# A fifth output bank, one bank each for the gate sums and the turned update, and bo added to x by ScalarE

## The chip, the cores and the metric

The kernel runs on one Trainium2 chip, on all 8 of its cores at once. Every core runs the same program on its own share of the data and the cores do not exchange anything. The metric is the device time in microseconds of the slowest core.

## The reference

The input is x of 1 x 512 x 512 x 128 values in float32, with four 128 x 128 weight matrices and their biases:

```
a = x @ Wa + ba
b = x @ Wb + bb
g = sigmoid(x @ Wg + bg)
update[i, k, c] = sum over j of a[j, i, c] * b[j, k, c]
update = (g * update) @ Wo + bo
y = x + update
out = (y - mean(y)) * rsqrt(var(y) + 1e-5) * gamma + beta      (over the last axis)
```

All biases and gamma and beta are drawn at random, so that none of them may be left out.

## The kernel before, in words

Each core computes 128 x 256 of the 512 x 512 positions. It works in three stages.

**Projections** (0 to about 566 us in the profile). x is loaded in pieces, TensorE multiplies each by Wa or Wb (L469), VectorE adds the bias while it moves the products out of PSUM (L626, L636), 48 of the 128 channels stay in SBUF and 80 are spilled to HBM. Beside it the products of the resident channels are formed.

**Channel products** (to about 768 us). The spilled channels come back through a ring of five buffers, and TensorE forms update for each channel (L492). ScalarE and VectorE copy it out of PSUM into u_all.

**The finish** (from about 768 us to the end), which is where the change lies. The 128 x 256 positions of a core are 64 steps of 512 positions, four tiles of 128 each; four steps are a chunk, and two steps are a batch. For one step s the following is done. The letters are used from here on.

- G, the gate sums: TensorE multiplies the transposed x of the step by Wg into a bank of PSUM, ps_g (L504, `gate_product`). ScalarE takes the sigmoid into SBUF (L588, `sigmoid`).
- T, the turn: TensorE transposes four tiles of u_all into ps_t (L512, `turn`). VectorE multiplies it by the gate into `gated` (L692, `gating`).
- R, the residual: TensorE transposes the four tiles of x back into a bank of ps_o (L524, `residual`), which starts the sum of that bank.
- O, the output: TensorE adds bo to the bank by one matmul of three rows in bfloat16 (L529), since bo is there split into three bfloat16 parts that VectorE makes in a chain of ten instructions beside the channel products; then it adds gated @ Wo in four matmuls (L534, `output`).
- VectorE takes the statistics of the four tiles of the bank (L698, L703), and for each batch of two steps the scale and the shift in a chain of 11 instructions on 8 values per partition (L720 to L775), which are laid between the statistics of the two steps after it. The intermediate values of that chain are in the tile `small`.
- N, the normalising: ScalarE reads the bank and writes scale * y + shift into o_t (L602, `normalise`), four instructions.
- POOL multiplies half a chunk by gamma (L856) and adds beta (L858), SyncE stores a chunk. For the last chunk VectorE does both (L834, L837).

Each engine goes through a list that is written out by hand, and waits on semaphores. `AHEAD = 2` is how far G and T run ahead of O, `NORM_LAG = 4` is how far N runs behind on ScalarE. The orders per iteration s are:

```
TensorE: R(s), T(s+2), O(s), G(s+2)
ScalarE: N(s-4), sigmoid(s+2)
VectorE: statistics(s), gating(s+2), rest of statistics(s)
```

Before R(s) TensorE waits `normed` for N(s - BANKS), since R(s) overwrites the bank that N(s - BANKS) reads; with 4 banks that is N(s-4). ps_g and ps_t have two banks each, so that G(s) waits for sigmoid(s-2) and T(s) for gating(s-2). The eight banks of PSUM are thus 2 + 2 + 4. A chunk of x is reloaded (`reload`) once O of the chunk's last step is done, 12 steps before its use.

## Time and profile before

| | us |
|---|---|
| median of 3 runs | 1252.72 |
| lowest and highest run | 1235.84, 1253.03 |
| the profiled execution, its time | 1237.32 |
| its span (core 7, the slowest) | 1235.5 |
| spans of the 8 cores | 1212.5 to 1235.5 |
| mean granted TensorE clock of core 7 | 0.826 |
| busy time of TensorE, VectorE, ScalarE, POOL | 987.5, 548.3, 220.1, 255.1 |

The span is the time from the first to the last instruction of the core. Busy times are over the whole span. In the finish, the last 468 us, the page shows TensorE busy six to seven tenths, VectorE and POOL three tenths and ScalarE two tenths of each slice, with the DMA engines at one to two tenths. The granted clock is the share of TensorE's full clock that the throttle let through.

### The profile page before, as it was taken

The page shows a single profiled execution, that of the slowest core. Times are in us where ns is not written, and L with a number is a line of the kernel's source. Part 1 is how long each engine was busy: PE and PEld are TensorE (multiplying, and loading weights), DVE is VectorE, ACT ScalarE, POOL GpSimd, SP SyncE. Part 2 cuts the span into 40 slices and gives each one's busy share as a digit, 9 for nine tenths or more (in the row PEclk, how much of TensorE's full clock was granted, in tenths as well). Part 3 has the DMA queues.
Part 4 walks back from the last instruction along what each step waited for, and adds up shares of the span by engine and source line. Part 5 has one row for each costly group of instructions (what it writes and reads, how often), then busy time and mean ns, then how long its engine had stood idle before and what let it go on. Part 6 is the DMA issues. An engine that isn't in the chain of part 4 may idle for free.

```text
span 1235.5 us, 14065 instructions; the slowest of 8 cores (1212.5 to 1235.5 us)
## 1 busy us (share of the span) xinstructions
PE 987.5 (80%) x5456; PEld 854.2 (69%) x5456; DVE 548.3 (44%) x1516; ACT 220.1 (18%) x572; POOL 255.1 (21%) x227
## 2 busy tenths in 40 slices
PE   6678799987978698989998898777776677776774
PEld 6678789987878688988988887544444444444443
DVE  3445695558744496557100000433333333333335
ACT  0000340005100150000000001222223222223223
POOL 0000480008200291000000000133333333333333
PEclk9888788898987678779999999877777777677776
DMA  8999849997799957999999999122222222122001
GB/s 243 305 279 283 269 152 291 290 300 240 239 240 264 303 177 222 289 291 267 331 337 342 341 341 326 36 69 69 68 69 68 69 68 68 69 71 100 35 34 68
DMA packets 85896, 244.71 MB, mean 198 GB/s; under 512 B 3523, under 2 KB 65990, under 8 KB 66502
## 3 DMA queue, kind: packets, MB, share of 16 engines
q1 hardware_dynamic: 84816, 243.41, 63.2%
q8 instruction: 44, 0.72, 0.2%
q10 hardware_dynamic: 1014, 0.40, 0.2%
q14 instruction: 22, 0.18, 0.1%
HBM read 164.10 MB, written 79.69 MB: 197 GB/s over the span
## 4 chain that ended last, share of the span: by engine, by line
PE 49%; DMA 27%; DVE 12%; ACT 8%; issue 3%; SPq 0%; ACTq 0%; DVEq 0%
DMA ab_scratch<-stage 17%; PE low_banks L469 15%; PE high_banks L534 9%; DMA ring<-ab_scratch 9%; ACT o_t L602 7%; PE low_banks L504 6%; PE high_banks L524 4%; PE low_banks L512 4%; DVE low L168 3%; PE high_banks L492 3%; PE high_banks L529 2%; PE low_banks L492 2%; DVE resident L626 2%; DVE stage L626 2%; DVE u_all L210 2%
## 5 line engine op out<-in xcount | busy, mean ns | idle before, releaser
L469 PE MATMUL low_banks<-w_ab,x_piece 128*128 128x128 f32 x3072 | 411.8, 304 | 64.8 <-DVE stage L636 29.1
L469 PEld LDWEIGHTS low_banks<-w_ab,x_piece 128*128 128x128 f32 x3072 | 405.9, 219 | 68.7 <-issue 68.7
L626 DVE TENSOR_TENSOR resident<-low_banks,bias_ab 128x384 f32<-128x384 f32 x192 | 106.6, 555 | 208.4 <-PE low_banks L469 130.9
L856 POOL TENSOR_TENSOR o_t<-o_t,gamma_b 128x1024 f32<-128x1024 f32 x30 | 71.2, 2372 | 609.5 <-ACT o_t L602 609.5
L168 POOL TENSOR_TENSOR low<-resident,high 128x320 fp32r<-128x320 f32 (+2 forms) x160 | 112.8, 741 | 354.4 <-ACT high L162 354.4
L698 DVE BATCH_NORM_STATS2 stats<-high_banks 128x6 f32<-128x128 f32 x256 | 71.5, 291 | 248.9 <-PE high_banks L534 248.9
L524 PEld LDWEIGHTS high_banks<-ident,x_t 128*128 128x128 f32 x256 | 32.3, 160 | 198.6 <-ACT o_t L602 197.0
L524 PE MATMUL high_banks<-ident,x_t 128*128 128x128 f32 x256 | 50.8, 331 | 128.8 <-ACT o_t L602 128.8
L162 ACT ACTIVATE high<-resident 128x320 fp32r<-128x320 f32 (+1 forms) x240 | 73.3, 383 | 384.2 <-DVE stage L626 332.2
L534 PEld LDWEIGHTS high_banks<-w_o,gated 128*128 128x128 f32 x512 | 106.2, 307 | 24.7 <-issue 24.7
L534 PE MATMUL high_banks<-w_o,gated 128*128 128x128 f32 x512 | 122.8, 416 | 0.0
L626 DVE TENSOR_TENSOR stage<-low_banks,bias_ab 128x640 f32<-128x640 f32 x128 | 104.2, 814 | 0.0
L588 ACT ACTIVATE gate<-low_banks,bias_g 128x512 f32<-128x512 f32 x64 | 44.0, 689 | 317.9 <-PE low_banks L504 317.9
L602 ACT ACTIVATE o_t<-high_banks,shift,scale 128x128 f32<-128x128 f32 x256 | 96.1, 465 | 7.4 <-DVE shift L775 7.4
L492 PE MATMUL high_banks<-ring 128*128 128x256 f32 x320 | 82.9, 417 | 10.3 <-DMA ring<-ab_scratch 10.3
L504 PE MATMUL low_banks<-x_t,w_g 128*128 128x512 f32 x128 | 90.4, 800 | 0.0
L492 PEld LDWEIGHTS high_banks<-ring 128*128 128x128 f32 x320 | 78.4, 335 | 14.8 <-DMA ring<-ab_scratch 14.0
L492 PE MATMUL low_banks<-ring 128*128 128x256 f32 x320 | 82.1, 412 | 6.6 <-DMA ring<-ab_scratch 6.5
L492 PEld LDWEIGHTS low_banks<-ring 128*128 128x128 f32 x320 | 77.8, 335 | 10.8 <-DMA ring<-ab_scratch 10.8
L858 POOL TENSOR_TENSOR o_t<-o_t,beta_b 128x1024 f32<-128x1024 f32 x30 | 70.3, 2345 | 2.4
L190 PE MATMUL high_banks<-low,high 128*128 128x256 f32 x144 | 49.2, 342 | 22.8 <-DVE low L168 22.7
L168 DVE TENSOR_TENSOR low<-resident,high 128x320 fp32r<-128x320 f32 (+1 forms) x80 | 57.4, 772 | 13.9 <-DMA ab_scratch<-stage 13.9
(48 smaller groups left out, 699.2 us busy)
## 6 DMA issues: line engine op xcount, KB each, us to landing
x_piece<-in_x_cols SPq DMA_DIRECT2D x80, 1024.0 KB, 9.8
ab_scratch<-stage SPq DMA_DIRECT2D x48, 1280.0 KB, 12.5
ring<-ab_scratch SPq DMA_DIRECT2D x40, 1536.0 KB, 19.1
x_t<-in_x_tokens SPq DMA_DIRECT2D x16, 1024.0 KB, 6.6
out_dram<-o_t SPq DMA_DIRECT2D x15, 1024.0 KB, 8.0
out_dram<-o_t SPq DMA_DIRECT2D x4, 256.0 KB, 2.0
bias_ab<-in_L_conv_ba ACTq DMA_DIRECT2D x1, 64.0 KB, 3.3
w_ab<-in_L_conv_Wa SPq DMA_DIRECT2D x1, 64.0 KB, 2.4
```

The costliest lines, as they stand in the source:

```text
L162: last = self.nc.scalar.activation(self.halves(self.high, n)[:, blocks, :], source, ACT.Copy)
L168: last = instructions.tensor_tensor(self.halves(self.low, n)[:, blocks, :], source, self.halves(self.high, n)[:, blocks, :].bitcast(F32), ...
L469: last = nc.tensor.matmul(c.ps_ab[:, step % PSUM_SLOTS, i, :], c.x_piece[:, piece % X_SLOTS, part * STEP_COLS + i, :], c.w_ab[:, P:2 * P] ...
L492: last = nc.tensor.matmul(banks[:, n, :].rearrange("p (b i) -> p b i", i=BLOCK), a_rows, b_rows, start=tile == 0 and n % 2 == 0, stop=tile ...
L504: nc.tensor.matmul(c.ps_g[:, step % 2, :], c.w_g[:, :], c.x_t[slot][:, sub, :], start=True, stop=True).then_inc(gate_sums, 1)
L524: nc.tensor.matmul(c.ps_o[:, step % BANKS, t, :], c.x_t[slot][:, sub, t * P:(t + 1) * P], c.ident[:, :], is_transpose=True, start=t == 0, ...
L534: last = nc.tensor.matmul(c.ps_o[:, bank, t, :], c.gated[step % GATED_SLOTS][:, t * P:(t + 1) * P], c.w_o[:, :], start=False, stop=True, s ...
L602: last = nc.scalar.activation(o_step(step)[:, t, :], c.ps_o[:, step % BANKS, t, :], ACT.Identity, scale=c.scale[:, batch % 2, 2, i:i + 1], ...
L626: return nc.vector.tensor_tensor(out, products_of, bias, ALU.add)
L698: nc.vector.bn_stats(c.stats[:, step // BATCH % 2, step % BATCH * TILES + t, :], c.ps_o[:, step % BANKS, t, :]).then_inc(measured, 1)
L856: nc.gpsimd.tensor_tensor(tiles, tiles, by_row(c.gamma_b, rows), ALU.mult).then_inc(scaled, 1)
L858: nc.gpsimd.tensor_tensor(tiles, tiles, by_row(c.beta_b, rows), ALU.add).then_inc(finished, 1)
```

## The change

The change touches the finish and what prepares it.

- ps_o has five banks instead of four (`BANKS = 5`), ps_g and ps_t have one each, and the eighth bank holds `small`, which was in SBUF. `scale`, `factor`, `shift` and `stats` stay in SBUF.
- G(s) therefore waits for sigmoid(s-1) and T(s) for gating(s-1). R(s) waits for N(s-5).
- T(s+2) is issued after G(s+2) at the end of the iteration, instead of between R(s) and O(s).
- The matmul of bo is gone, and so are the ten instructions of VectorE that split bo, and a small load. ScalarE now adds bo to the x of the step in SBUF, in place, behind the sigmoid of the same step (one ACTIVATE of 128 x 512, called X below), and R(s) waits for it (`biased`). In the transposed x the channels are the partitions, so that bo is one value for each partition. The load of bo in that form comes at the start of the kernel, behind that of bg, and the first VectorE instruction waits for four loads instead of three.
- All PSUM is one tensor, which the profile will name banks.

```diff
-BANKS = 4
+BANKS = 5
...
-        self.ones3 = sb("ones3", [3, P], BF16)
-        self.bo_split = sb("bo_split", [3, P], BF16)
-        u_at = nc.sbuf_base
-        sb("arena", [P, (U_BYTES + REST_BYTES) // 4])
+        self.bias_o = sb("bias_o", [P, 1])
+        u_at = (nc.sbuf_base + 31) // 32 * 32
+        sb("arena", [P, (U_BYTES + REST_BYTES) // 4 + 8])
...
-        self.small = at("small", small + 2 * BATCH_TILES * 6 * 4, [P, 2, 6, BATCH_TILES])
...
-        self.ps_g = low_banks[:, 0:2, :]
-        self.ps_t = low_banks[:, 2:4, :]
-        self.ps_o = high_banks[:, :, :].rearrange("p b (t c) -> p b t c", t=TILES)
...
+        self.small = banks[:, 0, 0:12 * BATCH_TILES].rearrange("p (s n i) -> p s n i", s=2, n=6)
+        self.ps_g = banks[:, 1, :]
+        self.ps_t = banks[:, 2, :]
+        self.ps_o = banks[:, 3:8, :].rearrange("p b (t c) -> p b t c", t=TILES)
...
                 if sub == 0:
                     pe.wait_ge(x_in[slot], 16 * (step // SUBS // CHUNK_SLOTS + 1))
-                if step >= 2:
-
-                    pe.wait_ge(gates, step - 1)
-                nc.tensor.matmul(c.ps_g[:, step % 2, :], c.w_g[:, :], c.x_t[slot][:, sub, :],
+                if step >= 1:
+
+                    pe.wait_ge(gates, step)
+                nc.tensor.matmul(c.ps_g, c.w_g[:, :], c.x_t[slot][:, sub, :],
                                  start=True, stop=True).then_inc(gate_sums, 1)
 
             def turn(step):
 
-                if step >= 2:
-                    pe.wait_ge(gateds, step - 1)
+                if step >= 1:
+
+                    pe.wait_ge(gateds, step)
                 for t in range(TILES):
-                    last = nc.tensor.matmul(c.ps_t[:, step % 2, t * P:(t + 1) * P], c.u_all[:, :, step * TILES + t],
+                    last = nc.tensor.matmul(c.ps_t[:, t * P:(t + 1) * P], c.u_all[:, :, step * TILES + t],
                                             c.ident[:, :], is_transpose=True, start=t == 0, stop=True,
                                             skip_group_check=True)
                 last.then_inc(turned, 1)
 
             def residual(step):
                 slot, sub = place(step)
+                pe.wait_ge(biased, step + 1)
                 if step >= BANKS:
 
                     pe.wait_ge(normed, step - (BANKS - 1))
...
 
             def output(step):
                 bank = step % BANKS
-                nc.tensor.matmul(c.ps_o[:, bank], c.ones3[:, :],
-                                 c.bo_split[:, :].unsqueeze(1).to_broadcast([3, TILES, P]),
-                                 start=False, stop=False, skip_group_check=True)
                 pe.wait_ge(gateds, step + 1)
                 for t in range(TILES):
                     last = nc.tensor.matmul(c.ps_o[:, bank, t, :], c.gated[step % GATED_SLOTS][:, t * P:(t + 1) * P],
...
-            pe.wait_ge(bo_chain, BO_CHAIN)
             for step in range(STEPS):
                 residual(step)
-                if step + AHEAD < STEPS:
-                    turn(step + AHEAD)
                 output(step)
                 if step + AHEAD < STEPS:
                     gate_product(step + AHEAD)
+                    turn(step + AHEAD)
...
+            act.dma_start(c.bias_o[:, :], bo[:, None]).then_inc(bias_in, 16)
...
-            stored_tiles(act, ROW_TILES)
-            act.dma_start(c.bo_rest[:, :], bo[None, :].to_broadcast([3, P])).then_inc(bo_in, 16)
...
-            act.wait_ge(bias_in, 16 * 3)
+            act.wait_ge(bias_in, 16 * 4)
...
             def sigmoid(step):
                 act.wait_ge(gate_sums, step + 1)
                 if step >= 2:
 
                     act.wait_ge(gateds, step - 1)
-                nc.scalar.activation(c.gate[step % 2][:, :], c.ps_g[:, step % 2, :], ACT.Sigmoid,
+                nc.scalar.activation(c.gate[step % 2][:, :], c.ps_g, ACT.Sigmoid,
                                      bias=c.bias_g[:, 0:1]).then_inc(gates, 1)
+                slot, sub = place(step)
+                nc.scalar.activation(c.x_t[slot][:, sub, :], c.x_t[slot][:, sub, :], ACT.Identity,
+                                     bias=c.bias_o[:, 0:1]).then_inc(biased, 1)
...
-            dve.wait_ge(identity_ready, 1)
-            dve.wait_ge(bo_in, 16)
-            for i in range(3):
-                nc.vector.tensor_copy(c.bo_part[:, i, :], c.bo_rest[:, :]).then_inc(bo_chain, 1)
-                dve.wait_ge(bo_chain, 3 * i + 1)
-                nc.vector.tensor_tensor(c.bo_rest[:, :], c.bo_rest[:, :], c.bo_part[:, i, :],
-                                        ALU.subtract).then_inc(bo_chain, 1)
-                if i == 0:
-                    nc.vector.tensor_scalar(c.bo_sum[:, :], c.bo_part[:, 0, :], c.ident[0:3, 0:1], None,
-                                            ALU.mult).then_inc(bo_chain, 1)
-                else:
-                    nc.vector.scalar_tensor_tensor(c.bo_sum[:, :], c.bo_part[:, i, :], c.ident[0:3, i:i + 1],
-                                                   c.bo_sum[:, :], ALU.mult, ALU.add).then_inc(bo_chain, 1)
-                dve.wait_ge(bo_chain, 3 * i + 3)
-            nc.vector.tensor_copy(c.bo_split[:, :], c.bo_sum[:, :]).then_inc(bo_chain, 1)
...
-                nc.vector.tensor_tensor(c.gated[step % GATED_SLOTS][:, :], c.ps_t[:, step % 2, :],
+                nc.vector.tensor_tensor(c.gated[step % GATED_SLOTS][:, :], c.ps_t,
                                         c.gate[step % 2][:, :], ALU.mult).then_inc(gateds, 1)
```

TensorE, one iteration of the middle of the finish before the change (names that begin with x_t are buffers of transposed x, w_g and w_o the weights, ident the identity; what stands in brackets is the semaphore that the row waits for):

```order
L524 MATMUL high_banks<-ident,x_t_66 128x128 [waits normed]
L524 MATMUL high_banks<-ident,x_t_66 128x128 x3
L512 MATMUL low_banks<-ident,u_all 128x128 [waits gateds]
L512 MATMUL low_banks<-ident,u_all 128x128 x3
L529 MATMUL high_banks<-bo_split,ones 128x512
L534 MATMUL high_banks<-w_o,gated_73 128x128 [waits gateds]
L534 MATMUL high_banks<-w_o,gated_73 128x128 x3
L504 MATMUL low_banks<-x_t_67,w_g 128x512 [waits gates,x_in2]
L524 MATMUL high_banks<-ident,x_t_66 128x128 [waits normed]
L524 MATMUL high_banks<-ident,x_t_66 128x128 x3
```

and with the change:

```order
L517 MATMUL banks<-ident,x_t_64 128x128 [waits normed,biased]
L517 MATMUL banks<-ident,x_t_64 128x128 x3
L524 MATMUL banks<-w_o,gated_72 128x128 [waits gateds]
L524 MATMUL banks<-w_o,gated_72 128x128 x3
L495 MATMUL banks<-x_t_64,w_g 128x512 [waits gates]
L504 MATMUL banks<-ident,u_all 128x128 [waits gateds]
L504 MATMUL banks<-ident,u_all 128x128 x3
L517 MATMUL banks<-ident,x_t_64 128x128 [waits normed,biased]
L517 MATMUL banks<-ident,x_t_64 128x128 x3
```

The matmul of bo (L529) is gone, the row that waited for normed now waits for biased too, O follows R directly, and the turn stands behind the gate sums. The lines L524, L512, L534 and L504 of before are L517, L504, L524 and L495 of the changed kernel.

ScalarE, the same place before (gate is the sigmoid's result, o_t the normalised output):

```order
L588 ACTIVATE gate_76<-low_banks,bias_g 128x512 [waits gateds,gate_sums]
L602 ACTIVATE o_t_69<-high_banks,shift,scale 128x128 x4
L588 ACTIVATE gate_77<-low_banks,bias_g 128x512 [waits gateds,gate_sums]
L602 ACTIVATE o_t_69<-high_banks,shift,scale 128x128 [waits shifts]
L602 ACTIVATE o_t_69<-high_banks,shift,scale 128x128 x3
```

and with the change:

```order
L574 ACTIVATE gate_73<-banks,bias_g 128x512 [waits gateds,gate_sums]
L577 ACTIVATE x_t_65<-x_t_65,bias_o 128x512
L591 ACTIVATE o_t_67<-banks,shift,scale 128x128 x4
L574 ACTIVATE gate_74<-banks,bias_g 128x512 [waits gateds,gate_sums]
L577 ACTIVATE x_t_65<-x_t_65,bias_o 128x512
L591 ACTIVATE o_t_68<-banks,shift,scale 128x128 [waits out_stored2,shifts]
```

Each sigmoid has the addition to x_t behind it, which waits for nothing of its own. The order of normalising and sigmoid is as it was.

## Rows read from the trace of the kernel before

**Rows 1.** Busy time by stretch, 50 us of the finish: stretch, engines, clock, DMA.

```profile
core 7: us, PE busy (x) PEld busy (x) DVE busy (x) ACT busy (x) POOL busy (x), PEclk, DMA share, GB/s
900.00:950.00 50.00, 34.72 (x128) 22.60 (x128) 18.36 (x99) 14.64 (x35) 17.09 (x8) 0.74 0.28 84
```

**Rows 2.** Chain that ended last, one turn: start, us, engine and tile.

```profile
961.46 1.72 PE low_banks L504 x2
963.18 0.02 issue
...
963.79 1.52 ACT o_t L602 x4
965.30 0.04 issue
965.35 0.66 PE high_banks L524 x4
```

**Rows 3.** Waits of the finish: who waited for whom, us, times, longest.

```profile
PE high_banks L524 <- ACT o_t L602: 128.8, 59, 2.2
```

**Rows 4.** Timeline, early in the finish: start, busy us, engine, what, [idle before].

```profile
775.68 0.60 PE L524 MATMUL high_banks<-ident,x_t 128*128 128x128 f32 x4
...
776.81 0.38 PE L529 MATMUL high_banks<-bo_split,ones 3*128 3x512 bf16 x1
...
777.12 1.16 PE L534 MATMUL high_banks<-w_o,gated 128*128 128x128 f32 x8
...
778.12 1.02 PE L504 MATMUL low_banks<-x_t,w_g 128*128 128x512 f32 x2
...
778.98 0.60 PE L524 MATMUL high_banks<-ident,x_t 128*128 128x128 f32 x4
...
779.18 0.72 ACT L588 ACTIVATE gate<-low_banks,bias_g 128x512 f32<-128x512 f32 x1 [2.60 <-PE low_banks L504]
```

**Rows 5.** Timeline of TensorE, a step later in the finish.

```profile
949.69 1.11 PE L524 MATMUL high_banks<-ident,x_t 128*128 128x128 f32 x4 [2.18 <-ACT o_t L602]
...
951.59 0.60 PE L529 MATMUL high_banks<-bo_split,ones 3*128 3x512 bf16 x1
952.12 2.08 PE L534 MATMUL high_banks<-w_o,gated 128*128 128x128 f32 x8
953.99 1.91 PE L504 MATMUL low_banks<-x_t,w_g 128*128 128x512 f32 x2
```

**Rows 6.** Busy time by stretch, four short stretches, for the clock (columns as in Rows 1).

```profile
532.00:534.00 2.00, 2.00 (x17) 2.00 (x16) 0.72 (x1) 0.00 (x0) 0.00 (x0) 0.81 0.96 189
...
552.00:555.00 3.00, 3.00 (x16) 3.00 (x15) 0.34 (x1) 0.00 (x0) 0.00 (x0) 0.50 0.95 375
...
580.00:620.00 40.00, 40.00 (x173) 39.15 (x172) 11.38 (x22) 2.05 (x2) 0.00 (x0) 1.00 1.00 326
...
783.00:785.00 2.00, 2.00 (x14) 1.54 (x13) 1.48 (x10) 0.16 (x1) 0.00 (x0) 1.00 0.00 0
```

**Rows 7.** Groups of ScalarE by shape: count, busy us, mean ns, idle before.

```profile
L162 ACT ACTIVATE high<-resident 128x384 fp32r<-128x384 f32 x48 | 21.6, 516 | 115.3 <-DVE stage L626 97.9 <-PE high_banks L191 16.8
L578 ACT ACTIVATE u_all<-high_banks 128x1024 f32<-128x1024 f32 x5 | 5.1, 1025 | 88.0 <-PE high_banks L492 88.0
```

**Rows 8.** Timelines of POOL and VectorE, the same moment.

```profile
958.11 2.39 POOL L856 TENSOR_TENSOR o_t<-o_t,gamma_b 128x1024 f32<-128x1024 f32 x1 [10.72 <-ACT o_t L602]
960.58 2.34 POOL L858 TENSOR_TENSOR o_t<-o_t,beta_b 128x1024 f32<-128x1024 f32 x1
...
961.71 1.23 DVE L763 SCALAR_TENSOR_TENSOR small<-small,scale 128x8 f32<-128x8 f32 x1
```

**Rows 9.** Timeline, start of the finish.

```profile
768.72 1.88 PE L504 MATMUL low_banks<-x_t,w_g 128*128 128x512 f32 x4
...
771.26 1.27 ACT L588 ACTIVATE gate<-low_banks,bias_g 128x512 f32<-128x512 f32 x2
...
771.58 0.60 PE L524 MATMUL high_banks<-ident,x_t 128*128 128x128 f32 x4
```

**Rows 10.** Timeline, end of the finish: the last residual, and a stall of VectorE.

```profile
1219.44 1.06 PE L524 MATMUL high_banks<-ident,x_t 128*128 128x128 f32 x4
...
1219.90 2.32 DVE L720 TENSOR_SCALAR small<-small 128x8 f32<-128x8 f32 x1
```

More of the change, by code:

```diff
@@ L71 @@
 CHAIN = 10
-BO_CHAIN = 10
 NORM_LAG = 4
@@ L83 @@
 RING_AT = [CUTS_AT, 4096, 16384, 28672, 40960]
-BO_AT = 53248
 X_T_AT = [69632, 57344, 4096, 16384]
@@ L252, in __init__ @@
         self.ring = [at(f"ring{n}", rest + offset, [P, AB_BLOCKS, GROUP, BLOCK]) for n, offset in enumerate(RING_AT)]
-        self.bo_rest = at("bo_rest", rest + BO_AT, [3, P])
-        self.bo_sum = at("bo_sum", rest + BO_AT + P * 4, [3, P])
-        self.bo_part = at("bo_part", rest + BO_AT + 2 * P * 4, [3, 3, P], BF16)
         self.x_t = [at(f"x_t{n}", rest + offset, [P, SUBS, N]) for n, offset in enumerate(X_T_AT)]
@@ L261, in __init__ @@
         self.stats = at("stats", small, [P, 2, BATCH_TILES, 6])
-        self.small = at("small", small + 2 * BATCH_TILES * 6 * 4, [P, 2, 6, BATCH_TILES])
-        self.scale = at("scale", small + 4 * BATCH_TILES * 6 * 4, [P, 2, 3, BATCH_TILES])
-        self.factor = at("factor", small + 5 * BATCH_TILES * 6 * 4, [P, 2, BATCH_TILES])
-        self.shift = at("shift", small + 5 * BATCH_TILES * 6 * 4 + 2 * BATCH_TILES * 4, [P, 2, BATCH_TILES])
-        ps = lambda name, shape: ctx.enter_context(nc.psum_tensor(name, shape, F32))
-        low_banks = ps("low_banks", [P, 4, N])
-        high_banks = ps("high_banks", [P, 4, N])
-        self.ps_ab = low_banks[:, :, :].rearrange("p (s h) (i c) -> p s (h i) c", h=2, c=P)
-        self.ps_early = high_banks[:, :, :].rearrange("p b (n k) -> p b n k", n=2)
-        self.ps_u = [banks[:, :, :].rearrange("p b (n k) -> p (b n) k", n=2) for banks in (low_banks, high_banks)]
-        self.ps_g = low_banks[:, 0:2, :]
-        self.ps_t = low_banks[:, 2:4, :]
-        self.ps_o = high_banks[:, :, :].rearrange("p b (t c) -> p b t c", t=TILES)
+        self.scale = at("scale", small + 2 * BATCH_TILES * 6 * 4, [P, 2, 3, BATCH_TILES])
+        self.factor = at("factor", small + 3 * BATCH_TILES * 6 * 4, [P, 2, BATCH_TILES])
+        self.shift = at("shift", small + 3 * BATCH_TILES * 6 * 4 + 2 * BATCH_TILES * 4, [P, 2, BATCH_TILES])
+        banks = ctx.enter_context(nc.psum_tensor("banks", [P, 8, N], F32))
+        self.ps_ab = banks[:, 0:4, :].rearrange("p (s h) (i c) -> p s (h i) c", h=2, c=P)
+        self.ps_early = banks[:, 4:8, :].rearrange("p b (n k) -> p b n k", n=2)
+        self.ps_u = [banks[:, first:first + 4, :].rearrange("p b (n k) -> p (b n) k", n=2) for first in (0, 4)]
+        self.small = banks[:, 0, 0:12 * BATCH_TILES].rearrange("p (s n i) -> p s n i", s=2, n=6)
+        self.ps_g = banks[:, 1, :]
+        self.ps_t = banks[:, 2, :]
+        self.ps_o = banks[:, 3:8, :].rearrange("p b (t c) -> p b t c", t=TILES)
 def build(nc, x_cols, x_tokens, Wa, ba, Wb, bb, Wg, bg, Wo, bo, gamma, beta, out):
@@ L320, in build @@
         u_out_dve = sem("u_out_dve")
-        bo_in = sem("bo_in")
-        bo_chain = sem("bo_chain")
+        biased = sem("biased")
         x_in = [sem(f"x_in{s}") for s in range(CHUNK_SLOTS)]
@@ L618, in _ @@
         def _(dve):
-            dve.wait_ge(bias_in, 16 * 3)
+            dve.wait_ge(bias_in, 16 * 4)
             def add_bias(out, slot, first, count, is_b):
@@ L842, in _ @@
             nc.gpsimd.memset(c.ident[:, :], 0.0).then_inc(setup, 1)
-            nc.gpsimd.memset(c.ones3[:, :], 1.0).then_inc(setup, 1)
-            pool.wait_ge(setup, 2)
+            pool.wait_ge(setup, 1)
             nc.gpsimd.affine_select(out=c.ident[:, :], in_=c.ident[:, :], compare_op=ALU.not_equal, fill=1.0,
```

## The prediction

> **What bounds the kernel now.** I read the page first, for the stage: the change leaves the projections and the channel products as they are, apart from a small load, so only the finish from 768 us on can move. Then the busy times of 50 us of it [rows 1]. Nobody is busy throughout: TensorE 34.7 us of 50, VectorE 18.4, POOL 17.1, ScalarE 14.6, the DMA engines at a share of 0.28, the granted clock 0.74. Such a stage is held by a circle of waits. The chain of waits shows it [rows 2]: G ends, ScalarE starts its sigmoid 0.02 us later, then normalises for 1.52 us, and only then TensorE starts the next R. The reader is to see in these rows that 2.18 us pass between G and R, and in the waits that this happens 59 times, 128.8 us in all [rows 3]. The reason is in the lists. R(s) waits for N(s-4), which stands on ScalarE behind sigmoid(s+1), which waits for G(s+1), the last thing TensorE did. The fourth step back is always behind the newest gate.
>
> From R(0) at 771.58 [rows 9] to R(63) at 1219.44 [rows 10] are 447.9 us, 7.11 us for each of 63 steps. Early in the finish, while four banks were still free, the same step took 3.30 us, from R at 775.68 to R at 778.98 [rows 4], at a clock of 1.00 [rows 6]. Later a step is longer for two reasons: the 2.18 us, and a clock that is low for part of the step. With the low clock, R to G start takes 4.30 us [rows 5] where the early step has 2.44 [rows 4].
>
> **The fifth bank.** R(s) will wait for N(s-5), which stands ahead of sigmoid(s+1) on ScalarE. So it depends on the G of one iteration earlier, and the circle opens by one step of TensorE. To see that the wait is really gone, follow one step of 2.99 us (below) from the start of R(s) at 0: O(s) starts at about 0.44 and G(s+2) at 1.44. A sigmoid starts 1.06 us after its G does [rows 4], at 2.50, and N starts 0.61 behind the end of G, or about 0.6 after the sigmoid's start [rows 2], now with X between: X begins at 3.1 and ends at 3.7, N(s-3) runs from 3.7 to 5.2. R(s+2), which needs it, starts at 5.98. 0.8 us are left. N of an even step also needs the shift of its batch, which VectorE has about 1.2 us after O of the step three later, at 2.8 on the same scale in the iteration ahead of its use, while ScalarE comes to that N at 3.7. So R waits for nobody.
>
> **What TensorE itself needs.** A step at full clock without the matmul of bo: R and T 1.13 (775.68 to 776.81), O 1.00 (777.12 to 778.12), G 0.86 (778.12 to 778.98) [rows 4], together 2.99 us; the matmul of bo was the remaining 0.31. The order is a new one, O's weights now follow R directly, and R waits for one semaphore more; I add 0.06 for that and take 3.05. 63 steps are 192.2 us. Against 447.9 that is **-255.7 us**.
>
> **Cover for the rest.** In 50 us there are 7.03 steps now, so [rows 1] give a step of 2.61 us for VectorE, 2.08 for ScalarE and 2.43 for POOL, all below 3.05. To ScalarE comes X. No row has that shape from SBUF: the nearest are 128 x 384 at 516 ns below and 128 x 1024 at 1025 ns above [rows 7]. Between them it is nearer the first, and on a straight line 0.64 us; I take 0.63. ScalarE then needs 2.7 us of 3.05. VectorE waits in each step for T, which now ends later than the sigmoid's gate did, but its gating(s+2) can start at about 3.3 and O(s+2) wants it at 6.4. POOL's two instructions take 4.8 us [rows 8] of 6.1 for two steps. In the same rows a VectorE instruction of the batch chain, on 8 values, takes 1.23 us while POOL runs. At the end one of them takes 2.32 [rows 10]. Whether `small` in PSUM ends these stalls no row shows. If it doesn't, the worst is one such stall of up to 2.3 us in two steps of 6.1, on top of VectorE's 2.6 a step, which would take its slack; if it does, VectorE has more. I take the middle, nothing, as its 2.6 contain some stalls already. What reading 8 values from PSUM costs instead is bounded by nothing and by the same 0.15 us again, 1.6 us for 11 of them in two steps; alone that is covered too.
>
> The Trainium skill (SBUF — State Buffer, Who interferes with whom) says that POOL and VectorE take turns at a pair of SBUF ports, which VectorE needs for two SBUF inputs or a 2-port mode, for a whole instruction. By that rule the stalls end with `small` in PSUM and the sum stays as it is; the 1.23 and 2.32 us agree with such a lock.
>
> The DMA needs twice its rate, from 84 GB/s [rows 1]; the channel products moved 326 [rows 6], and a chunk of x has 12 steps, 36 us, to arrive. Costed at nothing: the chain of ten for bo, hidden beside the channel products, and the extra load at the start, between 0 and 0.5 us.
>
> **Single banks.** G(s+2) waits for sigmoid(s+1), T(s+2) for gating(s+1). On the scale above they ended at 0.2 and 1.0 of the step, G starts at 1.44 and T at 2.30. They bite only at the start, where nothing is ahead. There two Gs took 1.88 us from 768.72 [rows 9]. Now G(0) ends at 769.7, sigmoid(0) can't begin before 771.26, since ScalarE loads its table first, and ends near 771.95; then G(1), T(0), gating(0) of about 0.7 and T(1) follow in turn, 0.86 + 0.7 + 0.7 + 0.7. R(0) starts at 774.9 to 775.3 instead of 771.58: **+3.5 us**. TensorE idles more than 2 us there. After an idle stretch the rows have a clock of 0.50, three us long, in the projections [rows 6]. One step at half clock is 1.90 + 1.87 [rows 5] + 1.72 [rows 2] = 5.49 instead of 2.99: **+2.5 us**.
>
> **The end.** From R(63) to the end of the span are 16.1 us. The last step at full clock and without bo saves about 1.5, the stall of 2.32 goes too [rows 10], some of it into other waits: **-3 us**.
>
> **Sum**: 1237.3 (the profiled execution) - 255.7 + 3.5 + 2.5 - 3 = **984.6 us**. That execution is 15.4 us faster than the median shown, and it lies near the fastest of the runs. How much of that spread is in the first 768 us, which stay, the rows don't tell; I add half of it and predict 992 us, 970 to 1010 in this case.
>
> **The clock as a rival.** TensorE's clock in the finish is not sure to be 1.00. In the projections, where TensorE is busy without a gap, rows stand at 0.81; in 40 gapless us of the channel products at 1.00 [rows 6]. Which of the two a dense finish is like, the trace can't say, as it was dense for five steps only, at 1.00. From 5.49 us at half clock and 2.99 at full, a step is 0.49 + 2.50 / clock, at 0.81 thus 3.58, with the 0.06 3.64 us: 63 x 0.59 = 37 us more, **1029 us**. I give it 0.2.
>
> The Trainium skill (TensorE: Matmul & The Clock Gate, Part 1: The HAM clock gate) says that a die on which a third core starts dense matmuls is held at 13/16 of its clock as long as the load lasts. By that rule the finish would end at the 1029 us of this rival; the 0.81 of the projections agrees with it, the 1.00 of the channel products, on all 8 cores busy, does not.
>
> **Another engine bounds.** If X costs the upper bound of 1.02 us, ScalarE needs 1.52 + 0.6 + 1.02 and the gaps of its waits, some 3.3 us. TensorE then idles a little in every step and the clock can drop for part of it, as it does now. A period between 3.4 and 4.4, say 3.9, gives 63 x 0.85 = 54 us more, **1046 us**. Against it speaks the 0.8 us of slack. I give it 0.13.
>
> **Still in a circle (the other side).** The change might not take R off the newest gate: if the R that is issued finds the N it waits for behind sigmoid and X as before, because the batch's shift comes late or the lag is short by one, then X has been put into the circle. At the mixed clock that is 7.11 - 0.4 + 0.63 = 7.34 us a step, 14.5 + 3.5 us more: **1255 us**, within 2%; 0.02. But the idle time of TensorE grows from 2.18 to 2.81, and if that keeps the clock at half, the circle is 5.49 + 0.61 + 1.52 + 0.63 + 0.1 = 8.35 us, 63 x 1.24 = 78 us more with the start, **1319 us**, slower. It decides as soon as the idle time holds the clock down for whole steps. I give it 0.03. The lists speak against both.
>
> **How the numbers follow.** Full clock 0.62, clock at 0.81 0.2, another engine 0.13, the circle 0.05. The likeliest gives 992 us. The range of 970 to 1050 takes in the first two cases and half of the third. A measurement can tell about 2% here. The first three cases are all more than 15% faster: faster 0.95, same 0.02, slower 0.03.
>
> **What would show it.** In the finish R should wait for N no more, and TensorE be busy nine tenths or more at a clock near 1.00, with 3.0 to 3.1 us from one R to the next. X should be 0.6 to 0.65 us. ScalarE should be at nine tenths, and its wait for G short. L763's successor should take 0.15 us beside POOL. R(0) should start near 775 us. I am wrong in the clock if the rows show 0.81 in a dense finish; wrong in the cover if ScalarE or VectorE has no idle time left while TensorE has; wrong in the main step if R still waits for N in each step.

## The result and the profile after

| | before | after |
|---|---|---|
| median, us | 1244.28 (4 runs) | 975.0 (4 runs) |
| lowest and highest | 1229.79, 1253.03 | 969.68, 983.71 |
| profiled execution, span | 1237.32, 1235.5 | 969.68, 967.8 |
| mean granted clock of the slowest core | 0.826 | 0.911 |
| TensorE busy, us (share) | 987.5 (80%) | 825.9 (85%) |
| ScalarE busy, us | 220.1 | 258.9 |

The ratio is 0.792, with a 95% interval of 0.781 to 0.802. In a second measurement, of five rounds, it was 0.786 (0.783 to 0.789). A ratio compares only the executions in which no die of the chip showed a lower clock than the other, while the medians are over all executions, so that the two need not agree. The prediction was 992 us, 970 to 1050; one of the four executions, the profiled one, lies just below that range.

First the busy times of 50 us of the finish with the change, which answer to [rows 1]. The columns are the stretch, the five engines with their instruction counts, the clock and the DMA engines.

```profile
core 5: us, PE busy (x) PEld busy (x) DVE busy (x) ACT busy (x) POOL busy (x), PEclk, DMA share, GB/s
850.00:900.00 50.00, 50.00 (x333) 41.98 (x332) 41.88 (x265) 49.34 (x111) 43.53 (x19) 1.00 0.50 190
```

TensorE has no idle time left, at a clock of 1.00; it was 34.7 us at 0.74. ScalarE is at 49.3 of 50, though, and VectorE and POOL at more than four fifths. Four engines are now close together. On all 8 cores TensorE stood at 50.00 and the clock at 1.00 in this stretch.

The chain that ended last, one turn, which answers to [rows 2]: start, length, engine and tile.

```profile
860.53 0.44 PE banks L517 x4
860.97 0.89 PE banks L524 x8
861.86 0.86 PE banks L495 x2
862.72 0.55 PE banks L504 x4
863.27 0.44 PE banks L517 x4
```

No other engine is in it. R takes 0.44, O 0.89, G 0.86 and T 0.55 us, together 2.74, where [rows 2] had ScalarE between G and R. The waits of the finish from 770 to 955 us, which answer to [rows 3] (who waited for whom, us in total, times, longest):

```profile
DVE gated L665 <- ACT gate L574: 25.4, 62, 0.8
...
ACT gate L574 <- PE banks L495: 8.1, 5, 3.1
...
PE banks L517 <- ACT o_t L591: 1.0, 1, 1.0
```

R's 59 waits are one wait. ScalarE waited 317.9 us for G in the kernel before (the idle time ahead of its L588) and waits 8.1 now, nearly all at the start. The instructions in question, by group from 780 to 940 us (count, busy us, mean ns, idle before):

```profile
L577 ACT ACTIVATE x_t<-x_t,bias_o 128x512 f32<-128x512 f32 x58 | 41.3, 712 | 0.0
...
L736 DVE SCALAR_TENSOR_TENSOR banks<-banks,scale 128x8 f32<-128x8 f32 x28 | 4.4, 157 | 0.0
```

and two lines over the whole kernel, with minimum, median and maximum in ns, and the first and the last start in us:

```profile
L736 DVE SCALAR_TENSOR_TENSOR banks<-banks,scale x32: 155/157/174, 791.1 to 958.1; 128x8 f32<-128x8 f32 x32
...
L517 PE MATMUL banks<-ident,x_t x256: 272/273/299, 780.9 to 953.6; 128*128 128x128 f32 x128
```

L736 is the L763 of [rows 8], which took 1.23 us beside POOL; it never takes more than 0.174 now. The last row gives the length of the finish, from the first matmul of R(0) to the fourth of R(63). The start:

```profile
774.42 1.02 PE L495 MATMUL banks<-x_t,w_g 128*128 128x512 f32 x2
...
775.66 1.28 ACT L574 ACT_TABLE_LOAD   x1
776.96 0.69 ACT L574 ACTIVATE gate<-banks,bias_g 128x512 f32<-128x512 f32 x1
...
777.70 1.13 PE L495 MATMUL banks<-x_t,w_g 128*128 128x512 f32 x2 [2.26 <-ACT gate L574]
...
780.22 0.85 PE L504 MATMUL banks<-ident,u_all 128*128 128x128 f32 x4 [0.85 <-DVE gated L665]
...
780.91 0.60 PE L517 MATMUL banks<-ident,x_t 128*128 128x128 f32 x4
```

From the first G to R(0) are 6.5 us, against 2.9 in [rows 9]. G(1) waits for sigmoid(0), T(1) for gating(0).

**Where the 267.6 us between the two profiled executions went.** R(0) to R(63) was 447.9 us and is 172.4 (the last matmul row less 0.3 for R's own four): -275.5. The start is 3.6 longer, the stretch from R(63) to the end 14.5 us instead of 16.1: -1.6. The finish begins 5.7 us later on this core (774.4 instead of 768.7), in stages that the change leaves alone: from 580 to 700 us its granted clock was 0.81 to 0.83, where the core of the kernel before had 1.00. The sum is -267.8.

### The profile page after: what moved, and what is told of

The parts are those of the page before. It is cut to its first block, busy times and chain, and to the rows that moved or that the text cites. A ratio compares the mean times of both kernels' runs of the same rounds, so it can differ in the third digit from the quotient of the medians.

```text
span 967.8 us, 14047 instructions; the slowest of 8 cores (947.6 to 967.8 us)
## 1 busy us (share of the span) xinstructions
PE 825.9 (85%) x5392; PEld 774.3 (80%) x5392; DVE 523.3 (54%) x1506; ACT 258.9 (27%) x636; POOL 256.2 (26%) x226
## 4 chain that ended last, share of the span: by engine, by line
PE 53%; DMA 30%; DVE 15%; ACT 1%; issue 1%; SPq 0%; DVEq 0%
DMA ab_scratch<-stage 23%; PE banks L460 18%; PE banks L483 12%; DMA ring<-ab_scratch 6%; PE banks L524 6%; PE banks L495 6%; DVE low L166 5%; PE banks L504 4%; PE banks L517 3%; PE banks L198 3%; DVE resident L615 3%; DVE u_all L208 2%; DVE stage L615 2%; DMA x_piece<-in_x_cols 1%; DVE stage L625 1%; DVE u_all L206 1%
## 5 line engine op out<-in xcount | busy, mean ns | idle before, releaser
L460 PE MATMUL banks<-w_ab,x_piece 128*128 128x128 f32 x3072 | 391.4, 293 | 84.5 <-DVE stage L625 41.3
L460 PEld LDWEIGHTS banks<-w_ab,x_piece 128*128 128x128 f32 x3072 | 385.3, 209 | 88.8 <-issue 88.5
L615 DVE TENSOR_TENSOR resident<-banks,bias_ab 128x384 f32<-128x384 f32 x192 | 106.5, 555 | 213.3 <-PE banks L460 124.9
L483 PE MATMUL banks<-ring 128*128 128x256 f32 x640 | 169.4, 431 | 10.1 <-DMA ring<-ab_scratch 10.1
L483 PEld LDWEIGHTS banks<-ring 128*128 128x128 f32 x640 | 164.0, 323 | 15.5 <-DMA ring<-ab_scratch 14.3
L615 DVE TENSOR_TENSOR stage<-banks,bias_ab 128x640 f32<-128x640 f32 x128 | 104.1, 813 | 0.0
L591 ACT ACTIVATE o_t<-banks,shift,scale 128x128 f32<-128x128 f32 x256 | 95.8, 461 | 1.3 <-DVE shift L748 1.2
L671 DVE BATCH_NORM_STATS2 stats<-banks 128x6 f32<-128x128 f32 x256 | 70.3, 290 | 4.5 <-PE banks L524 1.0
L504 PEld LDWEIGHTS banks<-ident,u_all 128*128 128x128 f32 x256 | 47.3, 240 | 29.1 <-issue 27.8
L524 PE MATMUL banks<-w_o,gated 128*128 128x128 f32 x512 | 67.6, 275 | 0.0
L495 PE MATMUL banks<-x_t,w_g 128*128 128x512 f32 x128 | 65.6, 594 | 2.3 <-ACT gate L574 2.3
L524 PEld LDWEIGHTS banks<-w_o,gated 128*128 128x128 f32 x512 | 62.2, 192 | 0.0
```

The lines of the kernel that those rows point to most:

```text
L460: last = nc.tensor.matmul(c.ps_ab[:, step % PSUM_SLOTS, i, :], c.x_piece[:, piece % X_SLOTS, part * STEP_COLS + i, :], c.w_ab[:, P:2 * P] ...
L483: last = nc.tensor.matmul(banks[:, n, :].rearrange("p (b i) -> p b i", i=BLOCK), a_rows, b_rows, start=tile == 0 and n % 2 == 0, stop=tile ...
L495: nc.tensor.matmul(c.ps_g, c.w_g[:, :], c.x_t[slot][:, sub, :], start=True, stop=True).then_inc(gate_sums, 1)
L504: last = nc.tensor.matmul(c.ps_t[:, t * P:(t + 1) * P], c.u_all[:, :, step * TILES + t], c.ident[:, :], is_transpose=True, start=t == 0, s ...
L524: last = nc.tensor.matmul(c.ps_o[:, bank, t, :], c.gated[step % GATED_SLOTS][:, t * P:(t + 1) * P], c.w_o[:, :], start=False, stop=True, s ...
L591: last = nc.scalar.activation(o_step(step)[:, t, :], c.ps_o[:, step % BANKS, t, :], ACT.Identity, scale=c.scale[:, batch % 2, 2, i:i + 1], ...
```

## The experiments

The length of a step below is the stretch from R(0) to R(63), by the rows of R, over 63, and each kernel's profile is of its own slowest core.

**Four banks.** Is it the fifth bank?

```diff
-BANKS = 5
+BANKS = 4
-        self.ps_o = banks[:, 3:8, :]...
+        self.ps_o = banks[:, 3:7, :]...
```

> The changed kernel with four output banks instead of five (the eighth bank stays empty); all else as changed. Theory (the fifth bank opens the circle): R waits for the normalising of four steps before, behind the newest sigmoid and the addition of bo. A step from R to R goes from 2.74 us back to 7.0 to 7.5 us, with one wait of TensorE on ScalarE in nearly every step, the granted clock near 0.7, and the kernel takes 1220 to 1270 us. Rival (the new order and the single banks did it, the fifth bank only adds room): the step stays under 3.5 us and the kernel under 1020 us.

1224.5 us (1219.96 to 1225.47), a ratio of 0.981 (0.964 to 0.999); 6.53 us a step, a clock of 0.75 from 900 to 950 us. First the waits from 780 to 1200 us, then a turn of the chain:

```profile
PE banks L517 <- ACT o_t L591: 135.1, 58, 2.4
```

```profile
999.55 1.17 PE banks L495 x2
1000.73 0.02 issue
1000.75 0.03 ACT gate L574
1000.78 0.55 issue
1001.33 0.71 ACT x_t L577
1002.04 1.41 ACT o_t L591 x4
1003.45 0.14 issue
1003.59 1.09 PE banks L517 x4
1004.67 1.71 PE banks L524 x8
```

The circle is back, with X in it, and 0.19 of the 0.21 that the change takes off the ratio are gone. The rival falls. The step is shorter than the 7.0 to 7.5 that I expected, since T is not in the chain any more: TensorE does it while ScalarE has the chain. The next run, with four banks and X in the old order, takes 7.09 us a step, 0.56 more; it differs in the place of T, in the two banks each for G and T and in `small`. That it is the place of T is read from the chain, in which no T stands, and was not tested by itself. The opposite test, five banks in the kernel before with all else as it was, was not made.

**X alone.** The kernel before with X for the matmul of bo (the chain of ten that prepared bo goes with it), and nothing else.

```diff
+                pe.wait_ge(biased, step + 1)
...
-                nc.tensor.matmul(c.ps_o[:, bank], c.ones3[:, :], ...
...
+                nc.scalar.activation(c.x_t[slot][:, sub, :], c.x_t[slot][:, sub, :], ACT.Identity,
+                                     bias=c.bias_o[:, 0:1]).then_inc(biased, 1)
...
```

> The kernel before, with one part of the change alone: ScalarE adds bo to x in place and the matmul of bo is gone. Four output banks and two each for G and T as before. This is the prediction's other side: the addition is put into the circle. Theory: TensorE waits 2.18 + 0.6 = 2.8 us in every step, a step is 7.2 to 7.5 us at a clock near 0.7 and the kernel 0 to 25 us slower than before. Rival (the longer idle time holds the clock at half throughout): 8.3 us a step and 1300 us or more. Rival (the matmul's removal counts for more than the addition): faster than before by 5 to 20 us.

1253.4 us, a ratio of 1.000 (0.992 to 1.008), 7.09 us a step. R waited 155.3 us in 54 waits, 2.88 each where [rows 3] has 2.18:

```profile
PE high_banks L523 <- ACT o_t L599: 155.3, 54, 2.9
```

The addition lengthened the wait by 0.70 and TensorE's own work became shorter by as much (7.09 less 2.88 is 4.21, against 4.93), so that neither the theory's loss nor the rival's gain came. The clock was 0.74 from 900 to 950 us, as in the kernel before, so the dear half of the prediction's other side, a clock at half, is not what 2.88 us of waiting bring.

**The matmul of bo again**, in the changed kernel, without X.

```diff
-                pe.wait_ge(biased, step + 1)
...
+                nc.tensor.matmul(c.ps_o[:, bank], c.ones3[:, :], ...
...
-                nc.scalar.activation(c.x_t[slot][:, sub, :], ...
...
```

> The changed kernel, but bo is added by the bfloat16 matmul again (between R and O), with its chain of ten on VectorE, and ScalarE adds nothing to x. Theory A (the bo matmul costs its own 0.31 us and the new order gave the rest of what the step is shorter by): a step of 3.05 us, about 20 us more than the changed kernel. Theory B (the bo matmul also slows its neighbours, and that is what the sum missed): 3.25 to 3.35 us a step, 32 to 38 us more. Rival (ScalarE, 98% busy, is what holds the changed kernel at 2.74): with 0.6 us of ScalarE's work gone, the step is no longer or shorter than 2.74 plus 0.31 by up to 0.1.

1003.4 us (991.12 to 1018.86), 3.23 us a step, TensorE at 50.00 of 50 us. The chain:

```profile
861.64 0.44 PE banks L525 x4
862.08 0.32 PE banks L530
862.39 1.09 PE banks L535 x8
863.48 0.86 PE banks L504 x2
864.34 0.55 PE banks L513 x4
```

The matmul itself takes 0.32, and O, which follows it, 1.09 instead of 0.89. G, T and R are as in the changed kernel. The chain counts an instruction from the end of the one before it. The same step in the timeline, by the starts of the rows, puts the loss on both sides of the matmul:

```profile
864.73 0.60 PE L525 MATMUL banks<-ident,x_t 128*128 128x128 f32 x4
865.26 0.38 PE L530 MATMUL banks<-bo_split,ones 3*128 3x512 bf16 x1
865.57 1.16 PE L535 MATMUL banks<-w_o,gated 128*128 128x128 f32 x8
866.57 1.02 PE L504 MATMUL banks<-x_t,w_g 128*128 128x512 f32 x2
```

From R to the matmul are 0.53 us, from it to O 0.31, from O to G 1.00; the changed kernel has 0.44 from R to O and 0.89 from O to G. So 0.31 us are the matmul's own, and 0.2 more pass at its two ends. Together they are 0.52 us of TensorE for each step by the chain and 0.49 by the lengths of the steps, about 31 us of the result. Theory B holds in the main, just below its 3.25 us a step. Why the neighbours lose 0.2 (the other type, the three rows, or any matmul at that place) no run tells.

**`small` in SBUF.** The tile of the batch chain where it was before the change; its bank of PSUM stays empty.

```diff
-        self.small = banks[:, 0, 0:12 * BATCH_TILES]...
+        self.small = at("small", small + 2 * BATCH_TILES * 6 * 4, [P, 2, 6, BATCH_TILES])
...
```

> The changed kernel with the intermediates of the batch chain (small) in SBUF again, as before the change; the eighth bank stays empty. Theory (stalls of VectorE beside POOL end only because small is in PSUM): some of the 8-value instructions take 1 to 2.4 us again, VectorE is busy near the whole step, and the step grows from 2.74 to between 2.9 and 3.6 us, 10 to 55 us more in all. Rival (the stalls fit into VectorE's 16% idle time): the step stays at 2.74 and the time within 3 us.

1075.7 us (1069.61 to 1077.01), a ratio of 0.862 (0.851 to 0.873), 4.17 us a step. That is 87 us more than the changed kernel by the ratios and 100 by the medians, 1.6 to 1.8 times the upper end of what I expected. Groups of VectorE from 800 to 1040 us, and then the timelines of POOL and VectorE at one moment:

```profile
L736 DVE SCALAR_TENSOR_TENSOR small<-small,scale 128x8 f32<-128x8 f32 x28 | 35.2, 1259 | 0.0
...
L742 DVE SCALAR_TENSOR_TENSOR scale<-small,scale 128x8 f32<-128x8 f32 x28 | 31.9, 1138 | 0.0
...
L748 DVE SCALAR_TENSOR_TENSOR shift<-small,scale 128x8 f32<-128x8 f32 x28 | 23.3, 833 | 0.0
...
L725 DVE SCALAR_TENSOR_TENSOR scale<-scale,small 128x8 f32<-128x8 f32 x28 | 18.8, 671 | 0.0
```

```profile
905.29 2.38 POOL L828 TENSOR_TENSOR o_t<-o_t,gamma_b 128x1024 f32<-128x1024 f32 x1 [4.50 <-ACT o_t L591]
907.75 2.35 POOL L830 TENSOR_TENSOR o_t<-o_t,beta_b 128x1024 f32<-128x1024 f32 x1
...
905.90 1.80 DVE L736 SCALAR_TENSOR_TENSOR small<-small,scale 128x8 f32<-128x8 f32 x1
...
907.83 2.30 DVE L742 SCALAR_TENSOR_TENSOR scale<-small,scale 128x8 f32<-128x8 f32 x1
```

L736 ends at 907.70, 0.03 us after POOL's first instruction, L742 at 910.13, 0.03 after its second. Over the whole finish 60 of the 352 instructions of this chain began while an instruction of POOL was under way, and each of them ended within 0.04 us of POOL's end; the others took at most 0.18. They took 2.0 us in the mean, 1.85 of it waiting. That is nearly two stalls in two steps, where the kernel before had 29 in all, of 0.7 us each, 28 of them in L763. What that does to the rest is in the waits from 790 to 1030 us:

```profile
ACT o_t L591 <- DVE shift L748: 65.0, 25, 4.6
PE banks L504 <- DVE gated L665: 51.7, 26, 3.5
```

The shift comes late, and so does the gating, and T, which has one bank, waits for the gating. A part of the loss is the clock, 0.87 to 0.93 in the stretches of the finish. Behind a wait of 3.5 us for the gating, for one, O and G stood in the rows for 1.92 and 1.82 us instead of 1.06 and 1.02. The stretch with the lowest clock:

```profile
900.00:950.00 50.00, 38.03 (x198) 29.95 (x199) 46.95 (x173) 30.96 (x70) 25.37 (x12) 0.87 0.30 110
```

**The same without POOL's work.** `small` in SBUF, gamma and beta left out for all chunks but the last.

```diff
-                nc.gpsimd.tensor_tensor(tiles, tiles, by_row(c.gamma_b, rows), ALU.mult).then_inc(scaled, 1)
-                nc.gpsimd.tensor_tensor(tiles, tiles, by_row(c.beta_b, rows), ALU.add).then_inc(finished, 1)
```

> The kernel with small in SBUF once more (the one that took 4.18 us a step), with POOL's multiplication by gamma and addition of beta left out for all chunks but the last, so that this part of the result is missing; SyncE stores a chunk when it is normalised. Theory (the stalls of VectorE's 8-value instructions are waits for POOL): every one of them takes 0.13 to 0.18 us again, and the step is 2.74 us; the time near 975 us. Rival (small in SBUF is slow by itself, or its place is): the stalls stay and the step stays near 4.2 us.

977.9 us (973.43 to 987.33), 2.74 us a step, and the row of the longest staller, over the whole kernel:

```profile
L736 DVE SCALAR_TENSOR_TENSOR small<-small,scale x32: 148/149/166, 796.1 to 963.2; 128x8 f32<-128x8 f32 x32
```

The stalls are waits for POOL and nothing else. Without them this instruction takes 0.149 us from SBUF and 0.155 to 0.157 from PSUM; the eleven of the chain take 0.13 to 0.17 from SBUF here and 0.15 to 0.17 in the changed kernel. There 218 of the 352 begin while an instruction of POOL is under way, and none of these is longer than 0.18.

**The order of T.** The kernel just described, with T between R and O and two banks for T.

```diff
                 residual(step)
+                if step + AHEAD < STEPS:
+                    turn(step + AHEAD)
                 output(step)
                 if step + AHEAD < STEPS:
                     gate_product(step + AHEAD)
-                    turn(step + AHEAD)
...
```

> The kernel of the run above (small in SBUF, POOL left out), with T between R and O again, as in the kernel before, and two banks for T, so that this order adds no wait. Only TensorE's order differs. Theory A (a part of the 0.25 us a step that the prediction missed is the order: T next to another kind of matmul costs more than T next to R): the step is 2.8 to 3.0 us. Theory B (all of it was what the matmul of bo did to its neighbours): the step is 2.74 us as in the changed kernel's order.

991.3 us (988.15 to 992.38), 2.92 us a step. The chain, with R, T, O and G in this order, behind a G:

```profile
873.40 0.06 issue
873.46 0.63 PE banks L516 x4
874.09 0.58 PE banks L503 x4
874.67 0.89 PE banks L523 x8
875.56 0.86 PE banks L495 x2
876.42 0.51 PE banks L516 x4
876.94 0.58 PE banks L503 x4
```

G and O are as they were. R and T take 1.27 us in one step and 1.10 in the next, a short wait included, where the changed kernel has 0.99. So the early T costs 0.18 us a step, as theory A has it. By the starts of the rows R and T themselves are 0.06 us longer apart (0.46 and 0.59) than side by side (0.55 and 0.44); the rest is R, which starts 0.04 us late in one step and about 0.2 in the next. What R waits for there the rows don't say.

**More work for ScalarE.**

```diff
+                for half in range(2):
+                    act.wait_ge(spared, 2 * step + half)
+                    nc.scalar.activation(c.spare[:, :], c.x_t[slot][:, sub, half * N // 2:(half + 1) * N // 2],
+                                         ACT.Identity, bias=c.bias_o[:, 0:1]).then_inc(spared, 1)
...
```

> The changed kernel with 0.7 to 0.8 us more of ScalarE's work in each step (two ACTIVATEs of 128 x 256 that write a spare tile, nothing of the result changes). ScalarE needs 2.70 of 2.74 us in the changed kernel, so it becomes the bound. Theory: the step is ScalarE's 3.4 to 3.6 us, TensorE idles some 0.7 us in each, and the clock stays at 1.00; 1017 to 1030 us. Rival (the idle time brings the clock down for part of each step, as in the prediction's third case): a step of 3.7 us or more, a clock below 0.95 in the finish.

1029.2 us (two runs, 1017.99 and 1040.44), 3.61 us a step over the whole finish. The busy times:

```profile
850.00:900.00 50.00, 39.54 (x246) 31.46 (x245) 30.60 (x194) 49.15 (x110) 32.83 (x14) 1.00 0.38 145
```

ScalarE sets the step and TensorE idles a fifth of the time, but the clock stays at 1.00. This is the prediction's third case made on purpose, with more work than it assumed: the step is what ScalarE needs, 3.6 us, without the falling clock that its 3.9 for 3.3 us of work took in. (TensorE is 0.79 busy at a clock of 1.00 here, its idle time in one piece of 0.75 us in a step, against 0.69 at 0.74 in [rows 1] with pieces of 2.18 us.)

**Without X.** bo is not added at all.

```diff
-                nc.scalar.activation(c.x_t[slot][:, sub, :], ...
-                pe.wait_ge(biased, step + 1)
```

> The changed kernel without the addition of bo, which is missing from the result. Theory (TensorE is the bound and ScalarE, 98% busy, is covered): the step stays at 2.74 us, the start loses at most 0.7 us, the time is within 3 us of the changed kernel. Rival (ScalarE sets the step together with TensorE): the step falls below 2.7 us and the time by 3 us or more.

The chain reads 0.44, 0.89, 0.86 and 0.55 as in the changed kernel, a step of 2.74 (2.76 over the whole finish, whose first steps had a lower clock), with ScalarE at 38.3 us of 50 instead of 49.3. X is covered, and TensorE alone is the bound. The median of 992.7 us (971.0 to 999.65) is no measure of that: the profiled core began R(0) at 800.4 us, 19.5 us later than the changed kernel's, in the stages ahead of the finish. The granted clock of that core was 0.81 from 100 to 500 us, where the changed kernel's had 0.91; from 580 to 700 both had 0.81 to 0.83. So the part of the expectation on the whole time was not met, and the runs can't say why the clock of those stages differs. It does so in all kernels: in the slowest cores of the 13 profiles R(0) comes at 771.6 to 800.4 us. That is why the experiments are compared by the length of a step.

**The start.** Two versions, in five rounds together with the changed kernel. The first loads the sigmoid's table early.

```diff
+                if group == GROUPS - 1:
+                    act.wait_ge(bias_in, 16 * 4)
+                    nc.scalar.activation(c.warm[:, :], c.bias_g[:, 0:1], ACT.Sigmoid)
                 act.wait_ge(parts_done, (group + 1) * ROW_TILES)
```

The second also gives G(1) and T(1) banks that nobody uses yet.

```diff
-        self.ps_g = banks[:, 1, :]
-        self.ps_t = banks[:, 2, :]
+        self.ps_g = [banks[:, 1, :], banks[:, 0, :]]
+        self.ps_t = [banks[:, 2, :], banks[:, 7, :]]
...
-                if step >= 1:
+                if step >= 2:
...
-                nc.tensor.matmul(c.ps_g, c.w_g[:, :], c.x_t[slot][:, sub, :],
+                nc.tensor.matmul(c.ps_g[step == 1], c.w_g[:, :], c.x_t[slot][:, sub, :],
...
```

> The changed kernel, unchanged, as the measure for the two runs beside it. All theories: a step of 2.74 us, a ratio to the kernel before of 0.78 to 0.80, 6.5 us from the first G to R(0).

> The changed kernel with one ACTIVATE of 128 x 1 with the sigmoid function ahead of ScalarE's last copy out of PSUM, where ScalarE is idle for some 20 us, so that its table is loaded there. Theory (the start waits for sigmoid(0), which waits for the table): the table load of 1.28 us is no longer between the copy and the sigmoid, G to R(0) falls from 6.5 to 5.2 us, 1.3 us in all. Rival (the copy or the identity needs a table of its own, so that more loads come): the start is as long or longer.

> The run above, and G(1) goes into the bank of small and T(1) into the fifth output bank, which nobody uses at the start; from step 2 on as in the changed kernel. Theory (at the start the single banks cost what the prediction said, 3.5 us): R(0) comes 2.9 us after the first G, O(0) waits for gating(0) instead, and the finish is 3.5 to 5 us shorter than in the changed kernel, a ratio 0.003 to 0.004 lower. Rival (the idle time only moves to the wait of O(0) and T(2) for the first gates): less than 2 us gained.

| | first G to R(0), us | median, us | ratio to the kernel before |
|---|---|---|---|
| changed kernel | 7.8 | 977.42 (6 runs) | 0.7857 (0.7825 to 0.7888) |
| table early | 5.1 | 975.97 (8 runs) | 0.7839 (0.7797 to 0.7881) |
| and banks for G(1), T(1) | 2.9 | 969.47 (6 runs) | 0.7790 (0.7748 to 0.7832) |

The traces show a start shorter by 1.4 to 2.7 and by 3.6 to 4.9 us. The changed kernel's own start was 6.5 us in its first profile and is 7.8 here, not the 6.5 expected: behind the same 2.26 us in which TensorE waited for the gate, G(1) ran at full clock there (1.13 us) and at half clock here (2.07).

The cores show more of this. From the first G to the last R are 179.2 us on three cores of the changed kernel's first profile and 181.7 or 181.8 on the other five, which ran a step or so of the start at half clock. It is 177.8 on every core with the table early, and 175.6 to 175.8 on every core of the second version. So in the stretch that it changes the second version is shorter by 3.5 to 6 us. In the whole time its interval touches that of the changed kernel, and its median is lower by 8 us, more than the start explains; that the kernel as a whole is faster is likely and not settled.

## Why the prediction was right, and where it was off

1. *The circle.* Right: four banks bring it back and take away nine tenths of the gain. R no longer waits for ScalarE.
2. *TensorE's own step.* The mechanism was right and the size was off: 3.05 forecast, 2.74 measured, over 63 steps -275.5 us instead of -255.7. Three terms make up the 0.31. The 0.06 that I added for the new order had the wrong sign. I took O at 1.00 from [rows 4], but there it stood behind the matmul of bo; without it O is 0.89. R and T were 1.13 there, with that matmul behind them, and are 0.99 side by side. The step that failed was to read the cost of the removed matmul as the 0.31 us that it occupies, when its going also took 0.2 us off its two neighbours (measured with it put back: 0.49 to 0.52 us in all). The remaining 0.05 are about what the order gives (0.06 in the run with the early T).
3. *The clock.* The likeliest case held: 1.00 in a dense finish on all 8 cores. The rival of 0.81 did not come. What the Trainium skill states (TensorE: Matmul & The Clock Gate, Part 1: The HAM clock gate), a level of 13/16 for the whole die once three of its cores run dense matmuls, agrees with the 0.81 of the projections [rows 6] and not with the 140 us at 1.00 here. Nor was the level always that of a whole die: in the channel products of the profile after, from 580 to 620 us, cores 4 and 5 stood at 0.81 and the other six at 0.97 to 1.00, all of them busy.
4. *Cover.* The outcome was right, two sizes were not. X took 0.71 us, above my 0.63 and inside the bounds, and ScalarE was left with 0.04 us of a step, not 0.35. That R does not wait was thus nearer than the 0.8 us of slack made it look, though the run without X shows no gain. And VectorE's stalls, which I bounded by one of 2.3 us in two steps, were 3.3 us in two steps with `small` in SBUF (the four means shown, less 0.15 each), and 87 to 100 us in the end, the clock included. I counted the stalls from a trace in which POOL worked in a third of the time and met one instruction of the chain, L763, in 28 of 32 batches; at the new pace it meets two in the mean. The term was put at nothing, which is right for the changed kernel only because the stalls end in PSUM. That `small` moved there is thus the second half of this change. The DMA, costed at twice 84 GB/s, moved 190, and nobody waited for it. Here the Trainium skill (SBUF — State Buffer, Who interferes with whom) decides between my bounds: an exclusive port for VectorE instructions with two SBUF inputs, held for the whole of POOL's instruction. The two stalls shown end 0.03 us behind POOL's instruction, and both ways of removing them, PSUM or no POOL, work.
5. *The start.* 3.6 us for 3.5 forecast, in the two places named. The 2.5 us for a low clock behind it didn't come on core 5, the slowest of the first profile, where every stretch from 764 us on is at 1.00; they came on five of the other cores (181.7 or 181.8 us against 179.2). *The end*: -1.6 for -3.
6. *The other side.* With X in the old circle the kernel is as fast as before, within the 2% that its cheap half said, though a step took 7.09 us and not 7.34: the matmul of bo gave back 0.7 us at the mixed clock, not 0.4. The dear half, a clock at half throughout, was wrong as a mechanism: the wait grew to 2.88 us and the clock stayed at 0.74.

The total was forecast 15 us too high by the sum, 17 with the allowance for the median, which had no basis in the trace. The sum's own errors were larger and partly cancelled: 20 us too much for the steps and 2.5 for the clock on this core, against 5.7 us by which the stages ahead took longer and 1.4 that the end did not save. That part of the closeness is luck.

## What to carry to other kernels

When an engine waits in every step for something that stands behind the newest result in another engine's list, count how many results back it is: one buffer more can move it ahead of that result, and the gain is the whole circle, the clock included. Before such a step becomes short, look for what is rare only because the step is long; a stall that met one instruction in two steps of 7 us, for 0.7 us, met two in two steps of 4, for 1.85 us each. And a small matmul between others can cost more than its own place: price it by a kernel without it, or by neighbours that don't touch it.

## What the runs showed of the hardware

- A bfloat16 matmul of three rows among float32 ones cost 0.49 to 0.52 us: 0.31 of its own, and 0.1 each on the four matmuls ahead of it (0.44 to 0.53 from start to start) and behind it (0.89 to 1.00).
- TensorE's granted clock stayed at 1.00 in the run with more work for ScalarE, with one idle piece of 0.75 us in each step of 3.6; it was 0.87 to 0.93 with `small` in SBUF, with idle pieces of up to 3.5 us in some steps, and 0.74 with a piece of 2.2 or 2.9 us in each step of 7.1. Behind one and the same idle piece of 2.26 us at the start, some cores ran the next matmuls at full clock and others at half.
- The level of 0.81 showed on two cores of a die (cores 4 and 5, 580 to 620 us of the profile after) while the other two stood at 1.00, all four busy without a gap.
- VectorE's instructions on 8 values cost 0.13 to 0.17 us from SBUF and 0.15 to 0.17 from PSUM, so that moving such a chain to PSUM is nearly free, where those that begin beside POOL's instructions of 2.4 us take up to 2.3 us.
- ScalarE adds a bias in place to 128 x 512 in SBUF in 0.71 us, 0.61 from its start to that of the next instruction.
